# A causal mask by extra contraction rows and four 32-column products on the diagonal

## The diff under test

A whole 32-wide strip that lies above the diagonal is masked by six extra contraction rows: rows of `q_stack` and `k_stack` hold 65504, -65504 or 0, so that their product is a large negative number there and 0 elsewhere. The rows are made once by GpSimd and copied into place by two transfers. The row of the maximum moves from 96 to 102. The four 32x32 squares on the diagonal are masked by four products whose weights are 32 columns of the identity and whose results go to 32 partitions each, in place of one product of 128 columns.

```diff
@@
     KR = 3 * L
-    KM = KR + 1
+    STRIP = 32
+    STRIPS = 128 // STRIP
+    KF = KR + TB * (STRIPS - 1)
+    KM = KF + 1
+    ABOVE = 65504.0
...
+        q_rows = sb("q_rows", [KF - KR, T], f16)
+        k_rows = sb("k_rows", [KM - KR, T], f16)
@@ sync
+            def strip_rows():
+                sp.wait_ge(rows_step, 8)
+                sp.dma_start(q_stack[KR:KF, :, :, :, :].rearrange("p r c g t -> p (r c g) t"),
+                             q_rows[:, None, :].to_broadcast([KF - KR, R * CYC * G, T])).then_inc(rows_ld, 16)
+                sp.dma_start(k_stack[KR:KM, :, :, :].rearrange("p g c t -> p (g c) t"),
+                             k_rows[:, None, :].to_broadcast([KM - KR, G * CYC, T])).then_inc(rows_ld, 16)
+
             def step1(s, o, w, looped):
+                if not looped and s == 6:
+                    strip_rows()
...
-                        sp.dma_start(q_stack[KR:KM, :, b % CYC, g, :],
+                        sp.dma_start(q_stack[KF:KM, :, b % CYC, g, :],
                                      m_row[R * g:R * g + R, :]).then_inc(m_stacked[b % 2][g], 16)
@@ gpsimd, once, between identb and the wait for last_step
+            def strips(at, keep_from, slope, sign, fill):
+                return nc.gpsimd.affine_select(out=at, in_=at, compare_op=ALU.is_ge, fill=fill, base=keep_from,
+                                               pattern=[[sign, 128]], channel_multiplier=slope)
...
+            nc.gpsimd.memset(q_rows[:, :], ABOVE)
+            nc.gpsimd.memset(k_rows[:, :], 0.0).then_inc(rows_step, 1)
+            pool.wait_ge(rows_step, 1)
+            strips(q_half[0], 0, -STRIP, 1, 0.0)
+            strips(q_half[1], STRIP * top, -STRIP, 1, 0.0).then_inc(rows_step, 1)
...
@@ vector
-            nc.vector.memset(wkd_parts[:, :, G * L:128], 0.0)
-            nc.vector.memset(k_stack[KR:KM, :, :, :], M_UNIT).then_inc(dve_const, 1)
+            nc.vector.memset(wkd_parts[:, :, G * L:128], 0.0).then_inc(dve_const, 1)
@@ tensor
+                def strip_masks(at, mask):
+                    for j in range(STRIPS):
+                        strip = slice(STRIP * j, STRIP * j + STRIP)
+                        last = mm(at[strip, :, strip], identb[:, strip], mask[:, :, strip], start=False, stop=True)
+                    return last
+
                 def scores(b, u):
...
                     if b == 0 and u == 0:
+                        pe.wait_ge(rows_ld, 32)
                         pe.wait_ge(h_ok, B)
...
-                        mm(at[:, width * i:width * i + width], q_stack[0:KR, r, c, g, 128 * blk:128 * blk + 128], k_stack[0:KR, g, kc, 0:width],
+                        mm(at[:, width * i:width * i + width], q_stack[0:KF, r, c, g, 128 * blk:128 * blk + 128], k_stack[0:KF, g, kc, 0:width],
                            start=(i == 0), stop=False)
-                    mm(at[:, :].rearrange("p (h k) -> p h k", k=width)[:, :, 128 * blk:128 * blk + 128], identb[:, :], causal[:, 0:n, :],
-                       start=False, stop=True).then_inc(s_ps, 1)
+                    last = strip_masks(at[:, :].rearrange("p (h k) -> p h k", k=width)[:, :, 128 * blk:128 * blk + 128], causal[:, 0:n, :])
+                    last.then_inc(s_ps, 1)
...
                         mm(at[:, :], keys, q_stack[0:KM, 2 * part:2 * part + 2, c, g, :], start=True, stop=False)
-                        mm(at[:, :].rearrange("p (h q) -> p h q", h=2)[:, :, 0:128], identb[:, :], causal_t[:, :, :],
-                           start=False, stop=True).then_inc(st_ps, 1)
+                        strip_masks(at[:, :].rearrange("p (h q) -> p h q", h=2)[:, :, 0:128], causal_t[:, :, :]).then_inc(st_ps, 1)
```

More of the change, by code:

```diff
@@ L168, in layernorm_mla_attention_times_routed_ffn_gate @@
         pool_set, pool_const = sem("pool_set"), sem("pool_const")
+        rows_step, rows_ld = sem("rows_step"), sem("rows_ld")
         dve_const = sem("dve_const")
@@ L437, in _ @@
             nc.gpsimd.tensor_copy(identb[:, :], ident[:, :]).then_inc(pool_const, 1)
+            def strips(at, keep_from, slope, sign, fill):
+                return nc.gpsimd.affine_select(out=at, in_=at, compare_op=ALU.is_ge, fill=fill, base=keep_from,
+                                               pattern=[[sign, 128]], channel_multiplier=slope)
+            q_half, k_half = [[rows[:, 128 * j:128 * j + 128] for j in range(TB)] for rows in (q_rows, k_rows)]
+            top = STRIPS - 1
+            nc.gpsimd.memset(q_rows[:, :], ABOVE)
[3 more added lines that the diff above has]
+            strips(q_half[1], STRIP * top, -STRIP, 1, 0.0).then_inc(rows_step, 1)
+            strips(k_half[0], STRIP - 1, STRIP, -1, -ABOVE)
+            strips(k_half[1], STRIP * (1 - top) - 1, STRIP, -1, -ABOVE).then_inc(rows_step, 1)
+            pool.wait_ge(rows_step, 3)
+            strips(q_half[0], STRIP - 1, STRIP, -1, 0.0).then_inc(rows_step, 1)
+            strips(q_half[1], STRIP * (1 - top) - 1, STRIP, -1, 0.0).then_inc(rows_step, 1)
+            nc.gpsimd.affine_select(out=k_half[1], in_=k_half[1], compare_op=ALU.is_ge, fill=0.0, base=-top,
+                                    pattern=[[0, 128]], channel_multiplier=1).then_inc(rows_step, 1)
+            pool.wait_ge(rows_step, 6)
+            for j in range(TB):
+                nc.gpsimd.affine_select(out=k_half[j], in_=k_half[j], compare_op=ALU.is_ge, fill=M_UNIT, base=KF - KR - 1,
+                                        pattern=[[0, 128]], channel_multiplier=-1).then_inc(rows_step, 1)
             pool.wait_ge(last_step, 2)
```

## The computation

```python
def attention(x, wq, wk_down, wv_down, wk_up, wv_up, wo):      # x: 32 x 256 x 128, normalized
    q = (x @ wq).reshape(Bq, Tq, 2, 4, 128)                    # 2 key groups, 4 heads in each
    k_lat = (x @ wk_down).reshape(Bq, Tq, 2, 32)
    v_lat = (x @ wv_down).reshape(Bq, Tq, 2, 32)
    k = einsum('bkhl,ld->bkhd', k_lat, wk_up)
    v = einsum('bkhl,ld->bkhd', v_lat, wv_up)
    scores = einsum('bqhrd,bkhd->bhrqk', q, k) * 128 ** -0.5
    scores = where(tril(ones(256, 256)), scores, finfo.min)    # the causal mask
    y = einsum('bhrqk,bkhd->bqhrd', softmax(scores), v)
    return y.reshape(Bq, Tq, 1024) @ wo

xn = layernorm(x)
s = attention(xn, ...)
g = silu(routed_ffn(xn, ...))     # one expert of 8 for each sequence
return x + s * g
```

## Where the time went without the edit

| | us |
|---|---|
| median of 3 runs | 407.67 (405.9 to 409.04) |
| profiled execution: its own time | 407.25 |
| profiled execution: span of the trace | 405.5 |

### Profiler output for the unedited kernel

The page is one execution under the profiler, slowest core; times in us unless marked ns, Lnnn a source line. Parts: engine busy times, 40 slices in busy tenths (PEclk is TensorE's granted clock), DMA queues, the critical chain, the costliest instruction groups (busy, mean ns, idle before and its releaser), DMA issues.

```text
span 405.5 us, 15079 instructions
## 1 busy us (share of the span) xinstructions
PE 376.2 (93%) x4786; PEld 316.4 (78%) x4786; DVE 333.8 (82%) x857; ACT 318.7 (79%) x719; POOL 286.9 (71%) x367
## 2 busy tenths in 40 slices
PE   5999799999976999999999999999999999999664
PEld 1888799999954688788888888888888888877444
DVE  3549999999686888888889988889979998888562
ACT  1347588788747899898999989999899989988670
POOL 4226566777305688788888888888888888888550
PEclk9889999999999999999999999999999999999988
DMA  8435345555433333334352343433433334332101
GB/s 243 146 117 178 128 164 183 188 183 190 128 82 89 88 95 80 87 87 120 76 130 85 88 114 93 109 85 88 119 104 92 92 87 124 92 99 77 51 6 53
DMA packets 50971, 45.05 MB, mean 111 GB/s; under 512 B 5955, under 2 KB 40564, under 8 KB 50932
## 3 DMA queue, kind: packets, MB, share of 16 engines
q1 hardware_dynamic: 47666, 42.39, 37.2%
q10 hardware_dynamic: 3266, 2.16, 1.9%
HBM read 11.80 MB, written 4.19 MB: 39 GB/s over the span
## 4 chain that ended last, share of the span: by engine, by line
PE 74%; DVE 8%; ACT 5%; issue 4%; SPq 3%; DMA 3%; POOL 2%; ACTq 0%; DVEq 0%; POOLq 0%
PE bank L1182 9%; PE bank L1052 6%; PE bank L1165 6%; PE bank L1209 6%; PE bank L1030 6%; PE bank L1184 5%; PE bank L1233 4%; PE bank L1235 4%; PE bank L1234 4%; PE bank L1157 3%; PE bank L1210 3%; PE bank L1213 3%; PE bank L1040 3%; ACT big L624 2%; PE bank L978 2%
## 5 line engine op out<-in xcount | busy, mean ns | idle before, releaser
L499 POOL TENSOR_TENSOR big<-big 128x512 f16<-128x512 f32 x124 | 151.0, 1218 | 36.4 <-ACT big L624 23.0
L899 DVE TENSOR_REDUCE neg_max<-bank 128x2 f32<-128x512 f32 (+1 forms) x192 | 130.4, 683 | 13.7 <-PE bank L1184 12.1
L615 ACT ACTIVATE big<-bank 128x512 f32<-128x512 f32 x192 | 108.0, 587 | 27.6 <-PE bank L1210 21.8
L624 ACT CAST big<-big 128x512 f16<-128x512 f32 x192 | 111.4, 615 | 0.0
L1182 PE MATMUL bank<-k_stack,q_stack 96*128 96x128 f16 (+1 forms) x512 | 72.4, 245 | 5.5 <-DVE neg_max L899 2.9
L1233 PEld LDWEIGHTS bank<-v_w,big 128*128 128x128 f16 x768 | 60.7, 96 | 15.9 <-issue 7.3
L1233 PE MATMUL bank<-v_w,big 128*128 128x33 f16 x768 | 64.7, 178 | 7.3 <-DVE xn L913 5.0
L1235 PE MATMUL bank<-v_w,big 128*128 128x33 f16 x768 | 64.6, 178 | 0.0
L1234 PE MATMUL bank<-v_w,big 128*128 128x32 f16 x768 | 64.6, 178 | 0.0
L892 DVE TENSOR_TENSOR big<-big 128x512 f16<-128x512 f32 x68 | 55.1, 813 | 8.3 <-ACT big L624 6.3
L1234 PEld LDWEIGHTS bank<-v_w,big 128*128 128x128 f16 x768 | 59.4, 96 | 0.9
(11 more groups left out here) (171 smaller groups left out, 782.4 us busy)
## 6 DMA issues: line engine op xcount, KB each, us to landing
big<-big SPq DMA_DIRECT2D x32, 321.0 KB, 2.7
q_stack<-q_hi SPq DMA_DIRECT2D x64, 128.0 KB, 2.6
x_in<-L_attn_x SPq DMA_DIRECT2D x32, 128.0 KB, 2.2
q_stack<-q_lo SPq DMA_DIRECT2D x64, 64.0 KB, 2.2
x_in<-L_attn_x SPq DMA_DIRECT2D x16, 256.0 KB, 2.8
out<-zth SPq DMA_DIRECT2D x15, 256.0 KB, 2.9
v_w<-v_all SPq DMA_DIRECT2D x16, 132.0 KB, 2.1
k_stack<-k_parts SPq DMA_DIRECT2D x30, 64.0 KB, 2.1
```

The costliest lines, as they stand in the source:

```text
L499: nc.gpsimd.tensor_tensor(p_lo[:, b % 2, t, :], probs[:, t, :], p_hi[:, b % 2, t, :], ALU.subtract).then_inc(lo_rest, 1)
L615: nc.scalar.activation(probs[:, t, :], bank[4 + t % 2][:, :], ACT.Exp).then_inc(exp_ok, 1)
L624: nc.scalar.copy(p_hi[:, b % 2, t, :], probs[:, t, :]).then_inc(p_hi_ok, 1)
L899: nc.vector.tensor_reduce(neg_max[:, b % 2, blk, R * g + heads.start:R * g + heads.stop], bank[2 + u % 2][:, :].rearrange("p (h k) -> p h ...
```

## A guess before measuring

TensorE was taken to bound the kernel where the change acts. Two-head masks at 0.29 for 0.11 us and four-head masks at 0.315 for 0.22 add 46 and 6 us, 52 in all: 458 us, range 412 to 478.

## Measured

New time over old: 1.112, so slower.

| | us |
|---|---|
| median after, 4 runs | 452.6 (449.65 to 456.1) |
| median before, 4 runs | 406.78 (405.65 to 409.04) |
| ratio after to before | 1.112 (95% interval 1.103 to 1.122) |
| profiled execution after: span of the trace | 450.6 (before 405.5) |

The kernel became 11% slower. On the page of the kernel after, TensorE is still what the chain of waits runs through, with a larger share of a longer span, and every other engine's share has fallen. `L1209` is now the line of the 32-wide products.

What follows compares the result with a forecast made beforehand.

Steps and rivals of the forecast that it cites:

- TensorE bounds the attention stage: From 230 to 280 us, TensorE is busy 49.77 of 50.00 us, so a mask's cost is paid in full.
- changing between 128-wide and 32-wide products empties the array: At each mask on TensorE: an entry of about 0.10 us and an exit of 0.12 us.
- the other reading that these were gaps of issue: At the masks: the switch is free, saving about 8.5 us, for 399 us; chance of faster 0.18.
- strips run side by side, but start 0.024 us apart: Within each mask, the four strips overlap, with three starts of 0.024 us.
- the mis-sized term: The spacing between strip starts in each mask: three starts of 0.024 us.
- nothing else would count: Outside the masks: GpSimd's preparation and the two transfers under 1 us; the larger contraction adds no column.

## Looking back

### Why the prediction was right

**That TensorE bounds the attention stage, so a mask's cost is paid in full: right.** TensorE was busy 49.8 of 50 us there before and 49.4 after, both at the full clock, and an ordinary step of the pipeline, 8.31 us before, grew by 1.19 us where the ten masks of a step, read one by one, grew by 1.22.

**That changing between 128-wide and 32-wide products empties the array: right as a price, and this is the main cause.** The prediction read it from the one place in the old kernel that had such 32-wide products, by the gaps before and behind them, against the other reading that these were gaps of issue. After the change each of the 320 masks pays about 0.10 us on the way in, and its strips (the 32-wide products) then take about 0.15 us to the start of the next product. This makes a mask 0.14 or 0.05 us dearer, and by this count all of them 39 of the 45.8 us. Four runs bear it out. With four products per mask of full width, the count unchanged, the kernel took 411.4 us. With the old mask and one single 32-wide product ahead of it, 640 products fewer than the changed kernel has, it took 479.5. With the same products as the changed kernel, but with the masks in pairs, so that the 32-wide setting is visited only seven times per sequence instead of ten, it took 432.1, 20 us less. With the strips of the transposed scores issued twice, 512 more products inside the same visits, it took 455.2, 3 us more. The Trainium skill, TensorEngine Tiling (Array Packing), section Tiling Modes, says that a change of mode drains TensorE while a change of tile within the mode does not; the runs fit both, and add the price of 0.22 to 0.24 us for a visit, in and out. That the array runs empty is still a reading; what is shown is a price per visit that grows by only 0.03 us when a visit to a two-head mask holds eight strips and not four. Nor is it the number of weight columns by itself: the loop's transposes with 8 weight columns, whose results start at the first partition, follow full-width products and precede them without a gap (0.11 us each).

**That strips run side by side, but start 0.024 us apart: the first half right, the size wrong.** This is the mis-sized term. The spacing was an average over sixteen float32 products of 128 columns, and was put into the sum three times per mask. In the changed kernel four strips stand in 0.21 us where one is 0.20 long, so all three spacings together are about 0.01 us and not 0.07. The Trainium skill, TensorE: Matmul & The Clock Gate, section Measured speedup vs the span model, has a packed group last one product plus about 4 ns for each further one; the trace agrees, with 0.01 us for three. The old trace had it already: the sixteen products start in four rounds of four, at 27.99, 28.12, 28.23 and 28.34 us, and the four of a round within 0.02 us. The first four alone, and the last four alone:

```profile
27.99 0.32 PE L1143 MATMUL bank<-x_store 128*32 128x128 f32 x4
...
28.34 0.29 PE L1143 MATMUL bank<-x_store 128*32 128x128 f32 x4
```

The 0.11 us from round to round is what a float32 product of 128 columns takes elsewhere in this trace; the average had spread it over the four of a round. A mask therefore costs 0.25 and 0.27 us and not 0.29 and 0.315, and the masks add 39 us and not 52.

**That nothing else would count: nearly, and with luck in the total.** With four full-width products in place of the strips, the extra rows, their transfers and the added products together left about 5 us (411.4 against 406.5), of which the masks' 0.01 us each make 2 to 3. GpSimd's preparation ended at 6.4 us, before its next work at 8.08 us, which is where it stood before. Beside the masks' 39 us the sum lacked some 6 or 7: more waits for VectorE's remainders (4.9 us in all, 2.3 before) and 1.4 us at the end are among them, and the rest is not assigned. They made up for half of the 13 us that the mis-sized term had put in too much: 45.8 us measured against 51 predicted. So the total came closer than its terms.

**What stays open** is the granted clock while the pipeline fills. TensorE was busy 1.51 and 1.36 us of the two 2 us stretches from 114 to 118 us, and then the clock fell to its lower level (1.2 GHz) until 134 us. The kernel before was busy 1.11 and 1.64 us there, and its clock stayed at 1.00, so what made it fall is not shown. With the strips of the transposed scores issued twice it fell again (0.52 from 116 to 134 us); with one strip ahead of the old mask it stayed at 1.00. The filling ended 4.6 us later than in the kernel before, but with four full-width products per mask 3.1 us earlier. So it moves by some microseconds for reasons other than the strips, and the part of the clock in the 4.6 us was not separated from that of the masks.

### What to carry to other kernels

Before a full-width product is cut into 32-wide strips, count the visits to the strips and not the products: here each visit cost about 0.23 us, twice the 0.11 us of the product that it replaced, while the strips inside it cost next to nothing. Putting two masks into one visit gave back 0.22 us each time, but of all that was run the old single product was still the fastest; that strips pay where enough of them stand together was not shown. And an old kernel's rare stage, such as sixteen setup products, can price an operation that its main loop does not yet have, if one reads the gaps at both ends, and the start of each product inside rather than their average rate.

### What the runs showed of the hardware

Two sets of strips per mask, 1280 more products than in the changed kernel, took 494.0 us in one run. The loop of TensorE stood still for up to 4.8 us at each of four turns back, and instruction traffic rose from 0.39 to 1.06 MB. With 512 more products there was no such stop, and traffic was 0.43 MB. I read this as the loop's code being loaded anew once it is too long to be kept, which no run shows by itself; where between the two the limit lies was not tried. With the clock at 0.51 for 6 us behind one of the stops, the four turns made about 36 of the 41 us by which that kernel was slower than the changed one.
